# A graph layer with gated experts: early slots reordered, the experts' second layer turned, b2 in PSUM

## The diff under test

On VectorE and ScalarE the statistics and the chunks' normalising move within the early slots, from the start to behind some node stages, and ScalarE scales the previous chunk before it takes ln and exp of the new statistics. The experts' second layer has its outputs on partitions; its bias and relu come on ScalarE, and the gates are spread over 64 columns each by VectorE, turned on TensorE and multiplied in by VectorE on the way out of PSUM. b2 is copied once into each of the two PSUM banks of the aggregation, columns 128 to 383, and added to x from there.

```diff
         def raw_act(act, n):
+            if batch(n - 1) and batch(n - 1).chunk is not None:
+                chunk_norm(act, batch(n - 1))
             if batch(n):
                 batch_inv0(act, batch(n))
-            if batch(n - 1) and batch(n - 1).chunk is not None:
-                chunk_norm(act, batch(n - 1))
...
+        def keep_b2(dve):
+            dve.wait_ge(weights_landed, 16 * 9)
+            for n in range(2):
+                nc.vector.tensor_copy(p_agg[n][:, KD * WIN:KD * WIN + D], b2)
...
-        def d_xb(dve, m):
+        def d_xb(dve, m, bank_=p_agg[1]):
             dve.wait_ge(x_landed[m.par], 16 * (m.i + 1))
-            nc.vector.tensor_tensor(xt[:, m.par, :], xt[:, m.par, :], b2, ALU.add).then_inc(xb_ready, 1)
+            nc.vector.tensor_tensor(xt[:, m.par, :], xt[:, m.par, :], bank_[:, KD * WIN:KD * WIN + D], ALU.add
+                                    ).then_inc(xb_ready, 1)
...
             for e in range(NE):
-                last = nc.tensor.matmul(e2_out[:, e * EH2:(e + 1) * EH2], e1T[:, e, :], eW2[:, e, :],
+                pair, half = e // 2, e % 2 * EH2
+                last = nc.tensor.matmul(e2_out[half:half + EH2, pair * P:(pair + 1) * P], eW2[:, e, :], e1T[:, e, :],
                                         start=True, stop=True)
...
         def d_gtop(dve, m):
...
-            wait(dve, topwT_done, m.n)
+            wait(dve, h2T_done, m.n)
...
-            nc.vector.tensor_scalar(topw[:], gkeep[:], gsum[:, 4:5], None, ALU.mult).then_inc(gtop_step, 1)
-
-        def d_h2b(dve, m):
-            dve.wait_ge(s2_ready, m.n + 1)
-            wait(dve, h2_ready, m.n)
-            nc.vector.tensor_tensor(h2b[:], e2_out, eb2, ALU.add).then_inc(h2b_ready, 1)
+            nc.vector.tensor_scalar(topw[:], gkeep[:].unsqueeze(2).to_broadcast([P, NE, EH2]), gsum[:, 4:5], None, ALU.mult).then_inc(gtop_step, 1)

         def a_h2(act, m):
-            act.wait_ge(h2b_ready, m.n + 1)
-            act.wait_ge(gtop_step, GTOP * m.n + GTOP)
-            wait(act, h2T_done, m.n)
-            for e in range(NE):
-                s = slice(e * EH2, (e + 1) * EH2)
-                last = nc.scalar.activation(h2[:, s], h2b[:, s], ACT.Relu, scale=topw[:, e:e + 1])
+            act.wait_ge(e2_done, m.n + 1)
+            wait(act, h2T_ready, m.n)
+            b = COLS["eb2"][0]
+            for c in range(KD):
+                last = nc.scalar.activation(h2[:, c, :], e2_out[:, c * P:(c + 1) * P], ACT.Relu, bias=wpk[:, b + c:b + c + 1])
             last.then_inc(h2_ready, 1)
...
         def p_h2T(pe, m):
...
-                last = nc.tensor.transpose(h2T_out[:, c * P:(c + 1) * P], h2[:, c * P:(c + 1) * P], ident[:])
+                gate = topw[:, 2 * c:2 * c + 2, :].rearrange("p e n -> p (e n)")
+                last = nc.tensor.matmul(h2T_out[:, c * P:(c + 1) * P], gate, ident[:], start=True, stop=True)
...
-        def a_h2T(act, m):
-            act.wait_ge(h2T_done, m.n + 1)
-            wait(act, ffn_done, m.n)
-            nc.scalar.copy(h2T[:].rearrange("p c n -> p (c n)"), h2T_out).then_inc(h2T_ready, 1)
+        def d_h2T(dve, m):
+            dve.wait_ge(h2_ready, m.n + 1)
+            dve.wait_ge(h2T_done, m.n + 1)
+            wait(dve, ffn_done, m.n)
+            nc.vector.tensor_tensor(h2T[:], h2T_out.rearrange("p (c n) -> p c n", c=KD), h2[:], ALU.mult
+                                    ).then_inc(h2T_ready, 1)
...
+            def early(act, t, g):
+                if isinstance(t.n, int):
+                    raw_act(act, t.n * GROUPS + g + FIRST + 2)
+
             def slot(t, g):
                 if isinstance(t.n, int):
                     J = t.n * GROUPS + g
                     if J == 2:
                         act.wait_ge(weights_landed, 16 * 9)
-                    raw_act(act, J + FIRST + 2)
...
                 if g == 0:
                     node(a_inv2, act, t, 2)
+                    early(act, t, g)
                     node(a_topwT, act, t, 3)
-                    node(a_h2T, act, t, 3)
                 if g == 1:
                     node(a_xn2T, act, t, 2)
+                    early(act, t, g)
                     node(a_first, act, t, 2)
                 if g == 2:
                     node(a_gex2, act, t, 2)
                     node(a_a1, act, t, 1)
+                    early(act, t, g)
                     node(a_s2, act, t, 2)
                     node(a_h2, act, t, 2)
...
+            def early(dve, J):
+                if isinstance(J, int) and J + 1 < RAWG:
+                    raw_part(dve, J + FIRST + 2)
+
             def slot(t, g):
                 J, b = t.group(g)
-                if isinstance(J, int) and J + 1 < RAWG:
-                    raw_part(dve, J + FIRST + 2)
-                if isinstance(J, int) and J == 1:
-                    centre_dve(dve)
                 edge(edge_select, dve, t, g, -1)
                 edge(sources_ahead, dve, t, g, 0)
+                if g == 2:
+                    wait(dve, rows_used, J)
+                    node(d_xb, dve, t, 1, p_agg[(b - 1) % 2])
                 edge(edge_add, dve, t, g, 1)
                 if g == 0:
                     node(d_x2, dve, t, 2)
                     node(d_xn2, dve, t, 2)
+                    early(dve, J)
+                    node(d_h2T, dve, t, 3)
                     node(d_y, dve, t, 3)
                 if g == 1:
+                    early(dve, J)
+                    if isinstance(J, int) and J == 1:
+                        centre_dve(dve)
                     node(d_gmax, dve, t, 2)
                 if g == 2:
...
                     node(d_gsoft, dve, t, 2)
-                    node(d_xb, dve, t, 1)
+                    early(dve, J)
                     node(d_gtop, dve, t, 2)
-                    node(d_h2b, dve, t, 2)
```

More of the change, by code:

```diff
@@ L58, in weight_columns @@
                         ("eW1", KD * NE * EH1), ("eW2", NE * EH2), ("eW3", KD * D), ("gW", KD * NE),
-                        ("b2", D), ("eb2", NE * EH2), ("gb", NE), ("rows", D), ("b1", KD), ("sb1", KD), ("sb2", 1), ("eb1", NE), ("eps", 1)):
+                        ("b2", D), ("gb", NE), ("rows", D), ("b1", KD), ("sb1", KD), ("sb2", 1), ("eb2", KD), ("eb1", NE), ("eps", 1)):
         out[name] = (at, width)
@@ L129, in build @@
         e1T = sb("e1T", [P, NE, P])
-        h2 = sb("h2", [P, D])
+        h2 = sb("h2", [P, KD, P])
         h2T = sb("h2T", [P, KD, P])
@@ L142, in build @@
         gmax = sb("gmax", [P, 2])
-        h2b = sb("h2b", [P, D])
         gex = sb("gex", [P, NE])
@@ L150, in build @@
         gkeep = sb("gkeep", [P, NE])
-        topw = sb("topw", [P, NE])
+        topw = sb("topw", [P, NE, EH2])
         ident = sb("ident", [P, P])
@@ L191, in build @@
         out_bias = w("rows")
-        eb2, gb = w("eb2"), w("gb")
+        gb = w("gb")
         b2 = w("b2")
@@ L228, in build @@
         s1_ready, e1_ready, s2_done, e2_done, s2_ready = (sem(s) for s in ("s1_ready", "e1_ready", "s2_done", "e2_done", "s2_ready"))
-        h2b_ready = sem("h2b_ready")
         h2_ready, h2T_done, topwT_done, h2T_ready, topwT_ready = (sem(s) for s in ("h2_ready", "h2T_done", "topwT_done", "h2T_ready", "topwT_ready"))
@@ L837, in p_topwT @@
             pe.wait_ge(h2_ready, m.n + 1)
-            nc.tensor.transpose(topwT_out, topw[:], ident[:]).then_inc(topwT_done, 1)
+            nc.tensor.transpose(topwT_out, topw[:, :, 0], ident[:]).then_inc(topwT_done, 1)
         def p_h2T(pe, m):
@@ L1051, in last_tiles @@
                 a_topwT(act, Z)
-                a_h2T(act, Z)
                 a_xn2T(act, A)
@@ L1061, in last_tiles @@
                 a_topwT(act, A)
-                a_h2T(act, A)
                 a_gex2(act, B)
@@ L1066, in last_tiles @@
                 a_topwT(act, B)
-                a_h2T(act, B)
             act.wait_ge(flag_ready, 1)
@@ L1083, in _ @@
                     batch_inv0(act, general_batch(n))
-                node_work(act, [a_a1, a_inv2, a_xn2T, a_first, a_gex2, a_s2, a_h2, a_topwT, a_h2T])
+                node_work(act, [a_a1, a_inv2, a_xn2T, a_first, a_gex2, a_s2, a_h2, a_topwT])
         @block.tensor
@@ L1237, in last_tiles @@
                 d_xn2(dve, A)
+                d_h2T(dve, Z)
                 d_y(dve, Z)
@@ L1243, in last_tiles @@
                 d_gtop(dve, A)
-                d_h2b(dve, A)
                 d_gmax(dve, B)
@@ L1247, in last_tiles @@
                 d_gtop(dve, B)
+                d_h2T(dve, A)
                 d_y(dve, A)
-                d_h2b(dve, B)
+                d_h2T(dve, B)
                 d_y(dve, B)
@@ L1295, in _ @@
                 raw_part(dve, FIRST)
+                keep_b2(dve)
                 raw_part(dve, FIRST + 1)
@@ L1304, in _ @@
                 all_groups(dve, all_windows)
-                node_work(dve, [d_h, d_xb, d_x2, d_xn2, d_gmax, d_gsoft, d_gtop, d_h2b, d_y],
+                node_work(dve, [d_h, d_xb, d_x2, d_xn2, d_gmax, d_gsoft, d_gtop, d_h2T, d_y],
```

(2 more changed lines are left out.)

## The computation

```python
def _L0_gnn_ref(x, edge_src, edge_dst, edge_weight, eps, w1, b1, w2, b2):
    msgs = edge_weight[:, None] * x[edge_src]
    agg = jax.ops.segment_sum(msgs, edge_dst, num_segments=N)
    h = (1.0 + eps[0]) * x + agg
    h = jax.nn.relu(h @ w1 + b1)
    return h @ w2 + b2

def _L0_ffn_ref(x, ...):
    h = relu(einsum('baf,efh->ebah', x, eW1) + eb1[:, None, None, :])
    h = relu(einsum('ebah,ehg->ebag', h, eW2) + eb2[:, None, None, :])
    o = einsum('ebag,ego->ebao', h, eW3) + eb3[:, None, None, :]
    all_out = jnp.moveaxis(o, 0, -1)
    shared = _shared_mlp(x, sW1, sb1, sW2, sb2, sW3, sb3)
    gates = jax.nn.softmax(x @ gW + gb, axis=-1)
    topv, topi = jax.lax.top_k(gates, TOPK)      # TOPK = 2 of 4
    topw = jax.nn.softmax(topv, axis=-1)
    sel = jnp.take_along_axis(all_out, topi[:, :, None, :], axis=-1)
    return shared + jnp.sum(sel * topw[:, :, None, :], axis=-1)

x = x + _L0_gnn_ref(_layernorm(x), src, dst, edge_weight, ...)
x = x + _L0_ffn_ref(_layernorm(x)[None], ...)[0]
```

## Where the time went without the edit

| | before |
|---|---|
| time, median of 3 | 2190.58 us (2190.18 to 2193.03) |
| profiled execution: its own time, its span | 2183.76 us, 2181.9 us |
| GpSimd (POOL) busy | 1585.0 us, 73% |
| TensorE (PE) busy | 1890.6 us, 87% |
| VectorE (DVE) busy | 1271.2 us, 58% |
| ScalarE (ACT) busy | 627.9 us, 29% |
| gathers from `xn` | 1525 with 953 ns each, 460.2 us of issue time before them |
| chain that ended last | POOL 59%, issue 21%, PE 10%, DVE 4% |

### Profiler output for the unedited kernel

How to read it: one execution, slowest core, us unless ns; L and a number is a source line. 1 busy time by engine, 2 the same in 40 slices (tenths; PEclk the granted TensorE clock), 3 DMA queues, 4 the chain that set the end, 5 groups by cost and what they waited for, 6 DMA issues and landing times.

```text
span 2181.9 us, 47866 instructions
## 1 busy us (share of the span) xinstructions
PE 1890.6 (87%) x13215; PEld 1775.5 (81%) x13215; DVE 1271.2 (58%) x5985; ACT 627.9 (29%) x2112; POOL 1585.0 (73%) x1671
## 2 busy tenths in 40 slices
PE   2777998889998988899998988889898999898988
PEld 2766988888888887888888888888887888888887
DVE  7867665565555555565655555555655555555555
ACT  4344432222222222222222222222222222222223
POOL 7644677777777777777777777777777777777771
PEclk9977998988888889888888889898989889889889
DMA  9863444444444444444444444443444444444441
GB/s 352 269 195 116 117 125 126 119 125 119 126 118 127 125 119 126 118 126 119 125 120 125 120 125 125 119 126 118 127 118 126 120 125 126 119 125 119 127 118 50
DMA packets 150517, 287.57 MB, mean 132 GB/s; under 512 B 32048, under 2 KB 96048, under 8 KB 150480
## 3 DMA queue, kind: packets, MB, share of 16 engines
q0 software_dynamic: 79728, 217.82, 34.5%
q1 hardware_dynamic: 48864, 47.31, 6.8%
q10 hardware_dynamic: 21888, 22.02, 3.1%
HBM read 261.33 MB, written 25.69 MB: 132 GB/s over the span
## 4 chain that ended last, share of the span: by engine, by line
POOL 59%; issue 21%; PE 10%; DVE 4%; DMA 2%; ACT 2%; POOLq 1%; DVEq 0%; ACTq 0%; SPq 0%
POOL rows L284 59%; PE p_agg L594 4%; DVE bst L364 2%; ACT agg L482 1%; PE p_C L723 1%; DMA rows<-xn,idx 1%; PE p_B L717 1%; PE p_A L868 1%; DMA agg<-in_x 1%; POOLq L237 1%; DVE sel L577 1%; DMA xn<-agg 1%; PE p_A L865 1%; PE p_E L765 0%; PE p_F L642 0%
## 5 line engine op out<-in xcount | busy, mean ns | idle before, releaser
L284 POOL DMA_INDIRECT rows<-xn,idx x1525 | 1453.6, 953 | 471.1 <-issue 460.2
L594 PEld LDWEIGHTS p_agg<-sel,rows 128*128 128x128 f32 x6644 | 870.3, 213 | 259.2 <-issue 113.3
L594 PE MATMUL p_agg<-sel,rows 128*128 128x64 f32 x6644 | 893.8, 297 | 211.8 <-DMA rows<-xn,idx 94.4
L577 DVE TENSOR_SCALAR sel<-iota_f,relc,wc 128x64 f32<-128x64 f32 x1502 | 370.6, 334 | 17.3 <-issue 0.2
L874 DVE TENSOR_TENSOR y<-p_A,agg 128x256 f32<-128x256 f32 x98 | 41.6, 424 | 323.4 <-PE p_A L868 323.4
L723 PE MATMUL p_C<-xn2T,wpk 128*128 128x128 f32 x1568 | 214.1, 296 | 0.0
L723 PEld LDWEIGHTS p_C<-xn2T,wpk 128*128 128x128 f32 x1568 | 206.9, 213 | 0.0
L731 DVE TENSOR_TENSOR glog<-p_B,wpk 128x4 f32<-128x4 f32 x98 | 15.9, 162 | 314.4 <-PE p_B L717 314.4
L740 ACT ACTIVATE gex<-glog,gmax 128x4 f32<-128x4 f32 x98 | 29.2, 298 | 496.8 <-DVE gmax L735 496.7
L284 POOL DMA_INDIRECT rows<-in_x,src_i x119 | 112.9, 949 | 65.8 <-issue 33.8
L752 ACT ACTIVATE e1T<-p_C,wpk 128x128 f32<-128x128 f32 x392 | 112.0, 368 | 61.1 <-PE p_C L723 61.1
(11 more groups left out here) (112 smaller groups left out, 2177.3 us busy)
## 6 DMA issues: line engine op xcount, KB each, us to landing
rows<-xn,idx POOLq DMA_INDIRECT x1525
xn<-agg ACTq DMA_DIRECT2D x14, 896.0 KB, 5.6
xnt<-xn SPq DMA_DIRECT2D x98, 128.0 KB
xt<-in_x SPq DMA_DIRECT2D x98, 128.0 KB
out<-y SPq DMA_DIRECT2D x98, 128.0 KB
agg<-in_x ACTq DMA_DIRECT2D x10, 896.0 KB, 8.9
agg<-in_x SPq DMA_DIRECT2D x4, 896.0 KB, 11.8
rows<-in_x,src_i POOLq DMA_INDIRECT x119
```

The source lines that it names most:

```text
L284: nc.gpsimd.indirect_dma_start(rows[:, st.par, k, :], None, table, bass.IndirectOffsetOnAxis(at, 0)).then_inc(rows_landed[b], 16)
L577: last = nc.vector.tensor_scalar(sel[:, g, n, :], iota_f[:], edge_node_of(st, g, k), edge_weight_of(st, g, k), ALU.is_equal, ALU.mult)
L594: last = nc.tensor.matmul(bank_[:, c * WIN:(c + 1) * WIN], rows[:, st.par, K0[g] + k, c * P:(c + 1) * P], sel[:, g, k, :], start=(k == 0), ...
```

## Timing with the edit

Run time stayed within half a per cent, down by 0.16%.

The changed kernel takes 2186.24 us (median of 20 runs, 2182.18 to 2193.10) against 2190.77 us before (20 runs, 2184.34 to 2197.05). The ratio is 0.9984, with a 95% interval from 0.9976 to 0.9992: some 3.5 us faster, where 26.6 us were forecast, and above the range of 2142 to 2182 us. Single runs of one kernel spread over 11 to 13 us, so spans of one profile each are not compared here; parts of them are.

The account below looks back on a forecast made before the run. The prediction took GpSimd's gathers to bound the steady part and a VectorE-ScalarE latency chain the first tiles. From 2190.6 us it took 22 (early tiles), 4 (b2) and 1 (end): 2163.6, predicted as 2164 us, range 2142 to 2182.

Parts of the forecast that it names:

- GpSimd's pace bounds the steady part: Steady part: GpSimd sets the pace, 398 gathers in 500 us; node-stage changes pay there only if they alter the gather.
- The early tiles lie on the path: First tiles: a latency chain through VectorE and ScalarE rules; time saved starts GpSimd's bound part sooner and counts in full.
- VectorE becomes the limit there: Early tiles, 100 to 210 us: with node stages ahead, VectorE limits at an assumed 85% busy, saving some 22 us.
- the assumed share: Early tiles: VectorE was assumed to reach 85% busy, against 33.81 of 50 us before.
- The 52.3 us of waits: Early part: GpSimd's loss, 39.2 us to row buffers TensorE had not freed and 13.1 us to xn's last stored chunk.
- The way to end slower: Early tiles: VectorE waits in order for TensorE, statistics and selections come late, 3 us a tile, 2205 us; slower 0.06.
- b2 from PSUM: Steady part: adding b2 from PSUM returns up to 0.1 us a tile over 98 tiles, up to 10 us, counted 4.
- The wider topw: Steady part: the wider write of topw may take part of the gain from b2 in PSUM.
- One microsecond at the end: Kernel's end: two activations for h instead of four, one addition fewer and a product replacing a copy save 1 us.

## Looking back

### Why the prediction was wrong

The changed kernel is 0.16% faster, 2186.24 us against 2190.77, where 2164 us were forecast. The cause of that small gain is two parts of opposite sign that nearly cancel. The addition of b2, moved in VectorE's order and fed from PSUM, gains 6.8 us: with it alone in the old kernel the ratio is 0.9969. The new order of the early slots, which was to bring most of the gain, costs 6.8 us: with the old order put back into the changed kernel the ratio goes from 0.9984 to 0.9953, and the time to 2180.15 us. The turned layer of the experts is worth nothing that shows by itself: with it alone the ratio is 1.0009, interval 0.9996 to 1.0022. These parts don't add up to the 3.5 us exactly; each has an interval of some 3 us to either side, and the order's is wider.

- **GpSimd's pace bounds the steady part: right.** After the change it gathers 400 times in 500 us (398 before), with TensorE busy 442 us of them. The turned layer alone took ScalarE's busy time from 628 to 543 us over the whole kernel, and the time did not fall.
- **The early tiles lie on the path: right.** With two stages moved ahead in the changed kernel's early slots, ScalarE's copy of the turned gates and VectorE's product, and no other edit, it took 2170.81 us, 15.4 us less than the change and some 9 us less than the kernel with the old order (2180.15 us).
- **"VectorE becomes the limit there", for 22 us: the step that failed.** The prediction took the idle time of VectorE as recoverable, up to a busy share of 85%, once the node stages stood ahead of the statistics. The new order as it stood gave none of the 22 us and cost 6.8 us. The prediction did not go through ScalarE's order stage by stage. There the copy of the turned gates to SBUF (0.24 us) stayed behind the scaling of seven rows (3.55 us), which now starts later, as it waits for its factors from VectorE. TensorE's third stage waits for the copy, VectorE's `y` for the third stage, and the next statistics for `y`. TensorE's waits for the gates grew from 11.1 to 17.3 us, and those for the selections, built in the statistics' part that now comes later in its slot, appeared with 18.0 us. In all, TensorE's waits of 34.1 us from 90 to 235 us became waits of 35.3 us. VectorE was busy 33.07 of the 50 us from 150 to 200, against 33.81 before. With the copy alone put ahead of the scaling the changed kernel took 2174.31 us (ratio 0.9930), 12 us less, which is more than the order had cost: so this wait is what turned the order into a loss. It does not account for all that was missing. With VectorE's product put ahead of the statistics as well, VectorE was busy 40.31 of 50 us, 81% and near the assumed share, yet the order was then worth some 9 us and not 22. TensorE was busy 43.00 us of the 50 there, and the first gather of tile 7, which waits for the last stored chunk, started at 194.43 us against 194.85 before; only the first gather of tile 8 came earlier, by 7.0 us. Why the last chunk is not stored sooner stays open. The size was also taken from too short a stretch: from 100 to 210 us VectorE was busy 77.64 of 110 us, by which the same 85% gives 18.7 us and not 22. The 52.3 us of waits beside which the 22 us were set are those of 50 to 300 us.
- **The way to end slower was named, but as a slim chance.** It said that statistics and selections come late because VectorE waits in its order for TensorE, at 3 us a tile. The mechanism was there: from 90 to 235 us VectorE's waits for TensorE before `y` grew from 8.5 to 18.2 us, the longest from 2.1 to 5.6, and TensorE waited up to 5.2 us for selections. Its price was wrong. In the tiles before the last early one the 4 us lost came back later in the same tile, whose period was 33.1 us against 33.5 before. In the last one they did not: it took 32.4 us against 27.0. The loss of the order as measured is 6.8 us in all.
- **b2 from PSUM, "up to 10 us", counted as 4: right in kind, and mis-sized.** Measured 6.8 us (interval 0.9956 to 0.9981, so 4 to 10). The wider topw was feared to take part of it; the 85 gathers beside that write took 0.948 us, so it took none. But the ground that was given, the operand, is only a part of the mechanism. With b2 read from SBUF at the new place the changed kernel took the same time, ratio 0.9991 against 0.9984. What harms is an addition of two SBUF operands that starts 0.02 to 0.21 us ahead of a gather. Before the change 59 of 84 additions did, in the lockstep of the tiles, and those gathers took 1.04 to 1.16 us; the new place left 12 of 85 (counted in the kernel with b2 from SBUF). On gathers hit in the same way an operand in PSUM took the harm away altogether (0.947 us).
- **One microsecond at the end: not to be told.** The stretch behind the last gather went from 41.3 to 49.1 us in the profiled runs, with TensorE's granted clock from 2140 to 2160 us at 0.74 where it had been 1.00. In the profiles of the six other kernels it was 42.8 to 46.1 us, with the old end stages and the new. A microsecond can't be read from that.

The Trainium skill, "SBUF — State Buffer", section "Who interferes with whom", says that a VectorE instruction with both inputs in SBUF contends with a GpSimd instruction that reads SBUF. The traces bear this out: additions of two SBUF operands lengthened gathers to 1.215 us, and none with one operand in PSUM did. The Trainium skill, "SBUF — State Buffer", section "SBUF: two separate sides", says that whichever of the two starts first gets the shared ports for its whole instruction. For the addition that fits: the longer it ran on into the gather (about 0.22, 0.34 and 0.40 us), the longer the gather took (1.04, 1.16, 1.215 us). For the gather it doesn't, as by that rule an addition that starts anywhere within a gather would be held up; the additions that began 0.3 to 0.9 us into a gather took 0.42 us and left it at 0.95 to 0.97 us in the mean, as additions from PSUM did, so the measurement decides: only the start of a gather is touched. Two of the additions before the change did start within 0.02 us of a gather and took 0.45 and 0.47 us themselves, while the gathers took 0.94 and 0.95 us.

What stays open is how much of the 6.8 us belongs to the operand and how much to the place; the two kernels that differ in the operand alone differ by 0.07%, less than their intervals.

### What to carry to other kernels

When work is moved within an engine's order, go through each other engine's queue for the small copies that stay behind long work: idle time of the engine that looks like the next limit comes back only as far as such copies are moved too, and here even then not in full, some 9 us of the 22 forecast. Where a steady loop keeps engines in lockstep, an operation that disturbs another does so in nearly every turn or in nearly none; look at the starts of both, and a new place in the order may do as much as a new operand. A wait that every tile has may be made up in all of them but the last, so look at the last one. And when two parts of a change can be told apart, price them apart: here the 6.8 us of one part were about what the other threw away.

### What the runs showed of the hardware

- A gather of 128 rows on GpSimd takes 0.948 us undisturbed. With a VectorE addition of two SBUF operands (128 x 256, float32) that starts 0.2 us ahead it takes 1.04 us, with one that starts 0.1 us ahead 1.16 us, and with one that starts 0.02 to 0.03 us ahead 1.215 us. The same addition 0.3 us or more behind the start leaves it at 0.95 to 0.97 us, and one with an operand in PSUM does so at any of the starts that were seen, among them nine at 0.01 to 0.03 us ahead of a gather.
- Behind a wait of 5.19 us TensorE's granted clock was 0.50, and 24 matrices of the aggregation took 5.38 us; without the wait it was 1.00 and they took 2.79 us.
- The turned second layer costs TensorE no more: eight matrices with 64 stationary columns and 128 moving ones took 0.66 us together in 97 of 98 tiles, where eight with 128 stationary and 64 moving columns had taken 1.00 us in 92 of 98. Turning the spread gates takes four matrices in place of two, in the shorter of two times that occur 0.61 us in place of 0.38. That is some 0.1 us a tile less together.
